# Attention layers on one core: norm and variance roots merged, table scaling and up-projection bias moved

**Trace summary.** One profiled execution on the slowest core, in us unless ns is written; L12 is line 12 of the kernel. 1 busy time (PEld: TensorE's weight loads), 2 busy tenths in 40 slices (PEclk: granted clock), 3 DMA queues, 4 the chain that ended last, 5 costly groups with the idle time before them and its releaser, 6 DMA issues.

```text
span 4158.4 us, 125270 instructions
## 1 busy us (share of the span) xinstructions
PE 3913.8 (94%) x48616; PEld 2733.6 (66%) x48616; DVE 3824.3 (92%) x4452; ACT 2616.3 (63%) x3972; POOL 2678.2 (64%) x4716
## 2 busy tenths in 40 slices
PE   7999999997999999999999999999999999999997
PEld 4666666664666666666666666666666666666665
DVE  5888888887899999999999999999999999999995
ACT  4666666653566666666666666666666666666663
POOL 5566565545676766667666766666766667676773
PEclk9999999999999999999999999999999999999999
DMA  5445445541000010000110001100011000010000
GB/s 138 95 95 101 95 94 102 97 89 41 24 18 16 15 33 28 18 16 16 30 30 19 15 16 31 29 16 19 16 31 29 16 18 16 21 39 19 16 15 15
DMA packets 342442, 165.10 MB, mean 40 GB/s; under 512 B 114240, under 2 KB 337472, under 8 KB 341184
## 3 DMA queue, kind: packets, MB, share of 16 engines
q1 hardware_dynamic: 342208, 161.99, 17.5%
HBM read 115.67 MB, written 33.69 MB: 36 GB/s over the span
## 4 chain that ended last, share of the span: by engine, by line
PE 47%; DVE 38%; issue 10%; ACT 3%; POOL 1%; DVEq 0%; DMA 0%; ACTq 0%; SPq 0%; POOLq 0%
PE ps L1277 8%; PE ps L1050 8%; PE ps L1207 7%; DVE t L911 6%; DVE t L913 6%; PE ps L1334 4%; DVE ss L970 4%; PE ps L1056 4%; PE ps L1230 4%; DVE qn L1015 3%; PE ps L1113 3%; DVE den L958 3%; DVE kpad L825 3%; PE ps L1078 2%; ACT y L726 2%
## 5 line engine op out<-in xcount | busy, mean ns | idle before, releaser
L630 POOL TENSOR_TENSOR pn<-es,rden 128x1024 f32<-128x1024 f32 x192 | 367.2, 1912 | 647.1 <-DVE rden L960 647.1
L726 ACT ACTIVATE y<-ps 128x1024 f32<-128x1024 f32 x384 | 372.2, 1021 | 549.0 <-PE ps L1207 549.0
L634 POOL TENSOR_TENSOR t<-t 128x1024 f32<-128x1024 f32 x192 | 454.3, 2366 | 71.3 <-DVE t L913 71.1
L678 ACT ACTIVATE t<-ps,amx 128x512 f32<-128x512 f32 x512 | 347.5, 688 | 225.6 <-DVE amx L817 225.6
L911 DVE TENSOR_TENSOR t<-ps,tabl 128x1024 f32<-128x1024 f32 x384 | 466.7, 1215 | 7.5 <-ACT sq L751 4.4
L913 DVE TENSOR_TENSOR t<-ps,tabl 128x1024 f32<-128x1024 f32 x384 | 465.7, 1213 | 0.0
L636 POOL TENSOR_TENSOR t<-t 128x1024 f32<-128x1024 f32 x192 | 454.2, 2366 | 4.5 <-DVE t L913 4.5
L1015 DVE TENSOR_TENSOR qn<-t,rn 128x2048 f32<-128x2048 f32 x192 | 438.4, 2283 | 7.2 <-POOL rn L399 7.2
L970 DVE TENSOR_REDUCE ss<-sq 128x32 f32<-128x2048 f32 x192 | 436.6, 2274 | 0.0
L1056 PEld LDWEIGHTS ps<-cst,qn 128*128 128x128 f32 x3072 | 350.8, 142 | 123.6 <-DVE qn L1015 61.4
L817 DVE TENSOR_REDUCE amx<-ps 128x2 f32<-128x1024 f32 x256 | 310.8, 1214 | 110.4 <-PE ps L1078 110.3
(11 more groups left out here) (134 smaller groups left out, 8301.2 us busy)
## 6 DMA issues: line engine op xcount, KB each, us to landing
wm<-values_dram SPq DMA_DIRECT2D x128, 256.0 KB, 4.9
y<-values_dram SPq DMA_DIRECT2D x128, 256.0 KB, 4.8
values_dram<-qT SPq DMA_DIRECT2D x64, 256.0 KB, 2.4
tokens_dram<-x SPq DMA_DIRECT2D x96, 128.0 KB
xs<-tokens_dram SPq DMA_DIRECT2D x192, 64.0 KB, 1.8
xw<-tokens_dram SPq DMA_DIRECT2D x192, 64.0 KB, 1.9
xsh<-x SPq DMA_DIRECT2D x48, 128.0 KB
xsh<-x SPq DMA_DIRECT2D x48, 127.0 KB
```

Source lines behind the costliest of these rows:

```text
L634: nc.gpsimd.tensor_tensor(t1[:, 0:INNER], t1[:, 0:INNER], t2[:, 0:INNER], ALU.add).then_inc(l_rotq, 1)
L726: return act.activation(y[:].rearrange("p h (w q) -> p w h q", w=NW)[:, 2 * half:2 * half + 2], src.rearrange("p (w h q) -> p w h q", w=2, ...
```

**Timings so far.**

| what | value |
|---|---|
| time, median of 3 | 4156.19 us (4153.36 to 4157.89) |
| the profiled execution: time, span | 4160.24 us, 4158.4 us |
| busy: PE, DVE, ACT, POOL | 3913.8, 3824.3, 2616.3, 2678.2 us |
| chain that ended last | PE 47%, DVE 38%, issue 10%, ACT 3% |
| idle of DVE before `qn` (L1015), for the root on POOL | 7.2 us in 192 turns |
| root in one turn c=1: guess L979 starts, last of the twelve steps ends | 2605.69, 2609.80 us |
| means and variances L920 to L925 in the same turn | 2605.79 to 2607.08 us |
| small operations L928 and L930 on the variances | 0.17 and 0.20 us each |
| one step of the root: 128x32, 128x4 | 0.25, 0.20 us |
| PE before L1207, waiting for the transposition `pT` (L986), from 1250 us to the end | 87.8 us in 107 waits |
| shortest, median, longest L977 | 0.184, 0.248, 1.935 us |
| shortest, median, longest L901 | 0.410, 0.419, 2.125 us |
| granted TensorE clock | 0.989 |

**Reference program.**

```python
for i in range(DEPTH):                                     # DEPTH = 6
    x = attn_layer(shift_tokens(x), Wqkv[i], q_scale[i], k_scale[i], Wo[i]) + x
    x = ffn_layer(shift_tokens(x), ln_g[i], ln_b[i], W1[i], b1[i], W2[i], b2[i]) + x

# attn_layer: 16 heads of 64, windows of 32 queries over 64 keys
q = l2norm(q) * qs;  k = l2norm(k) * ksc
q = q * cos * scale + rotate_half(q) * sin * scale
k = k * cos * inv + rotate_half(k) * sin * inv
out = local_attention(q, k, v)

# ffn_layer
mu = x.mean(-1, keepdims=True)
var = ((x - mu) ** 2).mean(-1, keepdims=True)
xn = (x - mu) / jnp.sqrt(var + 1e-05) * g + bln
a, gate = jnp.split(xn @ W1 + b1, 2, -1)
return a * jax.nn.gelu(gate, approximate=False) @ W2 + b2
```

**Change tried.** One root takes the place of two. `ss`, `rn` and `rt` grow from 32 to 36 columns; the last four hold the variances, scaled to suit the same constants. In turns c=1 VectorE takes the statistics ahead of the sum of squares L970, one guess covers both, and GpSimd runs twelve steps over 36 columns (in all turns, though only c=1 needs the last four). The two products then wait for `l_qn`, the end of the normalisation, where they had followed the second root at once. The tables are scaled at the end of turn b=7, c=0. The up bias goes to columns of `ps_b`, in the bank of the output product `ps_o`; TensorE makes it ahead of that product, VectorE adds it right behind `pT`, and TensorE waits for it only ahead of the window products; the scaling of `w1s` stays where it was.

```diff
@@ -138,12 +138,12 @@
         qks = sb("qks", [P, 2, DH])
         mask = sb("mask", [P, H // 2, KEYS], BF16)
         msel = sb("msel", [P, 2, P], BF16)
-        ss = sb("ss", [P, 2 * H])
+        ss = sb("ss", [P, 2 * H + NU])
         c15 = sb("c15", [P, 2 * H])
-        root_const = sb("root_const", [P, len(ROOT_CONSTS), 2 * H])
+        root_const = sb("root_const", [P, len(ROOT_CONSTS), 2 * H + NU])
         floor_const = sb("floor_const", [P, 2 * H])
-        rn = sb("rn", [P, 2 * H])
-        rt = sb("rt", [P, 2 * H])
+        rn = sb("rn", [P, 2 * H + NU])
+        rt = sb("rt", [P, 2 * H + NU])
         mx = sb("mx", [P, H])
         den = sb("den", [P, H])
         rden = sb("rden", [P, H])
...
@@ -555,8 +554,9 @@
             for k, value in enumerate(ROOT_CONSTS):
                 nc.gpsimd.memset(root_const[:, k], value).then_inc(s_avg, 1)
             nc.gpsimd.memset(floor_const[:], NORM_FLOOR).then_inc(s_avg, 1)
+            nc.gpsimd.memset(ss[:], 1.0).then_inc(s_avg, 1)
             nc.gpsimd.memset(ones, 1.0).then_inc(s_avg, 1)
-            pool.wait_ge(s_avg, 3 + len(ROOT_CONSTS))
+            pool.wait_ge(s_avg, 4 + len(ROOT_CONSTS))
 
             def token_root(b):
 
...
@@ -635,18 +635,21 @@
                     pool.wait_ge(l_rk, t + 4)
                     nc.gpsimd.tensor_tensor(t1[:, INNER:2 * INNER], t1[:, INNER:2 * INNER], t2[:, INNER:2 * INNER],
                                             ALU.add).then_inc(l_rotk, 1)
-                    pool.wait_ge(l_gs, t + 4)
-                    newton(pool, l_rs, t + 3, rn[:], ss[:], rt[:], scaled=True)
+                roots = t + 4 if s.has(3) else L * NBLK + 1 + (s.static and s.b == NB)
+                if s.has(3) or c == 1 and s.ffn(1):
+                    pool.wait_ge(l_gs, roots)
+                    newton(pool, l_rs, roots - 1, rn[:], ss[:], rt[:], scaled=True)
                 if c == 1 and s.ffn(1):
                     n = s.f1
-                    pool.wait_ge(f_gs, n + 1)
-                    newton(pool, f_rs, n, frn[:], fhalf[:], frt[:])
+                    pool.wait_ge(f_mv, n + 1)
                     past(pool, f_xt, n)
+                    if s.has(3):
+                        pool.wait_ge(l_qn, t + 4)
                     nc.gpsimd.tensor_tensor(heads(fnt, NU), xsh[:], agg[:, :, 0:1].to_broadcast([P, NU, DIM]),
                                             ALU.subtract).then_inc(f_dv, 1)
                     pool.wait_ge(f_dv, n + 1)
-                    pool.wait_ge(f_rs, (n + 1) * RS_POOL)
-                    nc.gpsimd.tensor_tensor(heads(fnt, NU), heads(fnt, NU), frn[:].unsqueeze(2).to_broadcast([P, NU, DIM]),
+                    pool.wait_ge(l_rs, roots * RS_POOL)
+                    nc.gpsimd.tensor_tensor(heads(fnt, NU), heads(fnt, NU), rn[:, 2 * H:].unsqueeze(2).to_broadcast([P, NU, DIM]),
                                             ALU.mult).then_inc(f_xn, 1)
 
             layers(pool, turn)
...
@@ -924,11 +927,10 @@
                 for k in range(NU):
                     stat = nc.vector.bn_aggr(agg[:, k], st[:, k])
                 stat.then_inc(f_mv, 1)
+
+            def join_variances(n):
                 dve.wait_ge(f_mv, n + 1)
-                nc.vector.tensor_scalar(fhalf[:], agg[:, :, 1], EPS, 0.5, ALU.add, ALU.mult).then_inc(f_hv, 1)
-                dve.wait_ge(f_hv, n + 1)
-                nc.vector.tensor_scalar(frn[:].bitcast(I32), fhalf[:].bitcast(I32), -0.5, float(0x5F3759DF - (1 << 22)),
-                                        ALU.mult, ALU.add).then_inc(f_gs, 1)
+                nc.vector.tensor_scalar(ss[:, 2 * H:], agg[:, :, 1], EPS, ROOT_SCALE * ROOT_SCALE, ALU.add, ALU.mult).then_inc(f_hv, 1)
 
             def gate(n, c):
                 dve.wait_ge(f_g, n * NC + (c + 1))
...
@@ -939,16 +941,20 @@
 
             def ffn_bias(l):
 
+                past(dve, f_u, l * NB * NC)
+                dve.wait_ge(f_b, l + 1)
+                for half in range(2):
+                    c0 = half * NC
+                    nc.vector.tensor_tensor(b1s[:, c0:c0 + NC - 1], sm[:, 2 + c0:1 + c0 + NC], ps_b[:, c0:c0 + NC - 1], ALU.add)
+                    last = nc.vector.tensor_tensor(b1s[0:CH[-1], c0 + NC - 1:c0 + NC], sm[0:CH[-1], 1 + c0 + NC:2 + c0 + NC],
+                                                   ps_b[0:CH[-1], c0 + NC - 1:c0 + NC], ALU.add)
+                last.then_inc(f_bs, 1)
+
+            def ffn_scale(l):
+
                 dve.wait_ge(s_w1, (l + 1) * 32)
                 past(dve, f_u, l * NB * NC)
                 nc.vector.tensor_scalar(w1s[:], w1[:], sm[:, 0:1], None, ALU.mult).then_inc(f_w, 1)
-                dve.wait_ge(f_b, l + 1)
-                for half in range(2):
-                    c0 = half * NC
-                    nc.vector.tensor_tensor(b1s[:, c0:c0 + NC - 1], sm[:, 2 + c0:1 + c0 + NC], ps_x[:, c0:c0 + NC - 1], ALU.add)
-                    last = nc.vector.tensor_tensor(b1s[0:CH[-1], c0 + NC - 1:c0 + NC], sm[0:CH[-1], 1 + c0 + NC:2 + c0 + NC],
-                                                   ps_x[0:CH[-1], c0 + NC - 1:c0 + NC], ALU.add)
-                last.then_inc(f_bs, 1)
                 dve.wait_ge(f_bs, l + 1)
 
             def turn(s):
...
@@ -958,8 +964,6 @@
                     nc.vector.tensor_reduce(den[:], heads(es[:], H), X, ALU.add).then_inc(l_den, 1)
                     dve.wait_ge(l_den, t + 2)
                     nc.vector.reciprocal(rden[:], den[:]).then_inc(l_rd, 1)
-                if s.turn_of(NB - 1, 1) and not s.last:
-                    scale_tables(s.l + 1)
                 if s.has(3):
                     u = (c + 3) % NU
                     dve.wait_ge(l_sqq, t + 4)
...
@@ -967,24 +971,34 @@
                     rotate(0, u, pool3, l_rq)
                     dve.wait_ge(l_sqk, t + 4)
                     rotate(1, u, pool1, l_rk)
-                    nc.vector.tensor_reduce(ss[:], heads(sq[:], 2 * H), X, ALU.add).then_inc(l_ss, 1)
+                if c == 1 and s.ffn(1):
+                    statistics(s.f1)
+                if s.has(3):
+                    nc.vector.tensor_reduce(ss[:, 0:2 * H], heads(sq[:], 2 * H), X, ALU.add).then_inc(l_ss, 1)
                 if s.has(0):
                     dve.wait_ge(l_o, t + 1)
                     xb = x[:, bass.ds((s.b * NU + c) * DIM, DIM)]
                     nc.vector.tensor_tensor(xb, xb, ps_o, ALU.add).then_inc(l_x, 1)
+                if c == 1 and s.ffn(1):
+                    join_variances(s.f1)
                 if s.has(3):
                     dve.wait_ge(l_ss, t + 4)
-                    nc.vector.tensor_tensor(ss[:], ss[:], floor_const[:], ALU.max).then_inc(l_fl, 1)
+                    nc.vector.tensor_tensor(ss[:, 0:2 * H], ss[:, 0:2 * H], floor_const[:], ALU.max).then_inc(l_fl, 1)
                     dve.wait_ge(l_fl, t + 4)
+                if c == 1 and s.ffn(1):
+                    dve.wait_ge(f_hv, s.f1 + 1)
+                if c == 2 and s.ffn(1):
+                    dve.wait_ge(f_xn, s.f1 + 1)
+                if s.has(3) or c == 1 and s.ffn(1):
                     nc.vector.tensor_scalar(rn[:].bitcast(I32), ss[:].bitcast(I32), -0.5, float(0x5F3759DF),
                                             ALU.mult, ALU.add).then_inc(l_gs, 1)
-                if c == 1 and s.ffn(1):
-                    statistics(s.f1)
                 if s.has(1):
                     dve.wait_ge(l_p, t + 2)
                     past(dve, l_y, t + 1)
                     nc.vector.transpose(pT[:].rearrange("p n h q -> p n h q"),
                                         pn[:].rearrange("p (h n k) -> p n h k", h=H, n=2)).then_inc(l_pT, 1)
+                if s.turn_of(1, 1):
+                    ffn_bias(s.l)
                 if c == 0 and s.ffn(2):
                     gate(s.f2, 2)
                 if c == 1 and s.ffn(2):
...
@@ -997,7 +1011,7 @@
                         dve.wait_ge(s_accr, 16)
                         nc.vector.tensor_tensor(xb, xb, wm[:, bass.ds(s.batch(-2) * SEQ, SEQ)], ALU.add).then_inc(s_fin, 1)
                 if s.turn_of(1, 1):
-                    ffn_bias(s.l)
+                    ffn_scale(s.l)
                 if c >= 2 and s.ffn(1):
                     gate(s.f1, c - 2)
                 if s.has(2):
...
@@ -1013,11 +1027,13 @@
                     dve.wait_ge(l_rotk, t + 4)
                     past(dve, l_tk, t + 3)
                     nc.vector.tensor_tensor(heads(qn[:], 2 * H), heads(t1, 2 * H),
-                                            rn[:].unsqueeze(2).to_broadcast([P, 2 * H, DH]), ALU.mult).then_inc(l_qn, 1)
+                                            rn[:, 0:2 * H].unsqueeze(2).to_broadcast([P, 2 * H, DH]), ALU.mult).then_inc(l_qn, 1)
+                if s.turn_of(NB - 1, 0) and not s.last:
+                    scale_tables(s.l + 1)
 
             dve.wait_ge(s_tb, 16)
             scale_tables(0)
-            dve.wait_ge(s_avg, 3 + len(ROOT_CONSTS))
+            dve.wait_ge(s_avg, 4 + len(ROOT_CONSTS))
             layers(dve, turn)
 
 
...
```

(12 more changed lines are left out.)

**Forecast.** VectorE and TensorE were taken as both nearly full, so VectorE's losses ahead of pT move the end. Gains of 36, 9, 16 and 7 us less 4 us charged make 64 us: 4092 us predicted, range 4070 to 4122.

**After the run.** Change in run time: -2.2%.

| what | before | after |
|---|---|---|
| time, median | 4157.04 us (4 runs) | 4064.82 us (4063.03 to 4065.45, 4 runs) |
| ratio after to before | | 0.9778, 95% interval 0.9761 to 0.9795 |
| span of the profiled execution | 4158.4 us | 4063.6 us |
| busy: PE, DVE, POOL | 3913.8, 3824.3, 2678.2 us | 3898.9, 3765.7, 2512.1 us |
| granted TensorE clock | 0.989 | 0.992 |

The account below looks back on a forecast made before the run.

Parts of the forecast that it names:

- Turn c=2: In turns c=2, VectorE's small maximum is held less by GpSimd's addition: about 0.85 us in 46 turns, 36 us gained.
- Turn c=1: In turns c=1, VectorE loses one small operation: 0.2 us in 48 turns, 9 us gained.
- The wider, later root: GpSimd's root, 1.6 us later and four columns wider, should barely delay the normalisation; 4 us charged in all.
- The way to a slower kernel: Normalisation waits for the root 1.6 us per c=1 turn, 0.1 us in others: 90 us lost, 4185 us; slower 0.05.
- The up bias: TensorE's wait of 3.22 us for the bias leaves VectorE idle 2.82 us; removed in six layers, 16 us gained.
- The tables: Scaling the tables took 8 us too long; at the end of c=0 GpSimd is idle, so 7 us return.

**Why the kernel became faster, and why by more than was predicted.**

The main cause is the merged root with the two products behind the normalisation. With it alone the kernel took 4109.48 us, a ratio of 0.9877, which is 51 of the 92 us. Some 32 us of that came in the turns c=2, where an operation of VectorE is held by GpSimd for a shorter time, and 15 us in the turns c=1. (A turn handles one block of 128 tokens, b is its batch and c its place in the batch.) The moved bias alone gave 29 us (4131.24 us, ratio 0.9931), the moved tables alone 2 to 10 us (4154.56 us, ratio 0.9985). The product of the three ratios is 0.9794, that of the whole 0.9778 (0.9761 to 0.9795): the parts nearly add up. The prediction had the direction right, but its sum of 64 us fell 28 us short, and the measured 4064.82 us lies below its range of 4070 to 4122 us. The largest misses are the order of the small operations in the turns c=1 (11 us) and TensorE's clock behind the wait for the bias (10 us).

**Turn c=2, forecast 0.85 us in each, 36 us: right.** The prediction said that a 0.25 us operation of VectorE (the maximum of the squared norms and a floor) took 1.63 us since GpSimd was in an addition, and that GpSimd would come there about 1 us sooner without its second root. After the change the operation took 0.69 us, and the turn 15.54 us where it took 16.51. Why the second root kept the products so long can be seen before the change: one of its steps, 0.20 us elsewhere, met the normalisation, which had started 0.15 us ahead of it, and took 2.19 us:

```profile
2611.70 2.19 POOL L399 TENSOR_TENSOR frn<-frn,frt 128x4 f32<-128x4 f32 x1
```

So the products had come behind the normalisation anyway, with four more steps ahead of them. That VectorE and GpSimd hold each other off was tried directly: with the products started beside the normalisation, one of them began 0.08 us ahead of it, and the normalisation took 3.11 us, not 2.28, while the maximum fell to 0.25 us. The Trainium skill, SBUF — State Buffer, section "Who interferes with whom", states that a VectorE instruction with two SBUF inputs contends with a GpSimd instruction that reads SBUF. By that rule the two products cost VectorE least where VectorE has nothing with two SBUF inputs; the traces agree, since beside the reduction, the reciprocal and the rotation, which reads one input from PSUM, they took 1.04 us each and held nothing up.

**Turn c=1, forecast 0.2 us in each, 9 us: this step failed in its size.** The prediction took out one small operation at its duration. The turn fell by 0.44 us, from 16.94 to 16.50. The cost was not the operation but the waits of each small one for the one before. Before the change the timeline (start, duration) reads

```profile
2606.80 0.28 DVE L925 BATCH_NORM_AGGREGATE agg<-st 128x2 f32<-128x6 f32 x3
...
2607.11 0.17 DVE L928 TENSOR_SCALAR fhalf<-agg 128x4 f32<-128x4 f32 x1
...
2607.32 0.20 DVE L930 TENSOR_SCALAR frn<-fhalf 128x4 int32<-128x4 int32 x1
2607.44 1.23 DVE L986 STREAM_TRANSPOSE pT<-pn 128x1024 f32<-128x1024 f32 x1
```

and after it

```profile
2743.35 0.28 DVE L981 TENSOR_TENSOR x<-x,ps 128x128 f32 x1
2743.54 0.16 DVE L933 TENSOR_SCALAR ss<-agg 128x4 f32<-128x4 f32 x1
2743.61 0.18 DVE L986 TENSOR_TENSOR ss<-ss,floor_const 128x32 f32<-128x32 f32 x1
2743.83 0.18 DVE L993 TENSOR_SCALAR rn<-ss 128x36 int32<-128x36 int32 x1
2743.93 1.24 DVE L998 STREAM_TRANSPOSE pT<-pn 128x1024 f32<-128x1024 f32 x1
```

In these rows an operation that waits for the one before it starts 0.21 or 0.22 us behind that one's start; one that doesn't wait starts, after the change, 0.07 us (L986), 0.10 us (L998) or 0.19 us (L933) behind it, before that one has ended. Before, both operations on the variances waited, and the first stood behind the end of the aggregation. Now the only one left stands among operations that it doesn't wait for. With nothing changed but the order of these operations, and both operations and both roots kept, the same turn fell by 0.32 us (the turn behind it, where GpSimd still held VectorE, then rose by 0.28 us; in the whole change GpSimd comes earlier, and both turns fell). So about three quarters of the 0.44 us is order; this kernel's missing 0.24 us in some 46 turns is 11 us.

**The wider, later root, charged with 4 us: too much.** The prediction held that the root would still end under VectorE's other work. It ended 0.03 us ahead of the normalisation, whose waiting for the root rose from 7.2 to 7.8 us in the whole run, and the turns c=0 and c=3 stayed at 15.10 and 15.09 us. The way to a slower kernel that the prediction named, 1.6 us of waiting in each c=1 turn, did not come about.

**The up bias, forecast 2.82 us in each of six layers, 16 us: this step failed, for a part was left out.** The prediction took VectorE's 2.82 us of idle time behind TensorE's wait of 3.2 us, read in one layer, as that of all six. VectorE was idle there for 4.84 us in three layers, 3.57 us in one and 2.82 us in two. The turns with the bias and behind it lost 27 us when it was moved alone. With four unread products in TensorE's wait, the bias left where it was and VectorE idle for 2.73 us, these turns lost 10 us: that is what the clock cost, and the other 17 us are the wait that was forecast. In layer 1 before the change the 64 score products behind the wait took 3.64 us, against 1.95 us in layer 3, and the granted clock was 0.85 over 23 us around them, against 1.00. The Trainium skill, TensorE: Matmul & The Clock Gate, section "Part 1: The HAM clock gate", states that a clock gate halves TensorE's 2.4 GHz by how busy it has lately been; the run with the four products agrees, as the work alone kept the clock at 1.00. The turn that the prediction read lay in a layer where the clock held. In another execution with this part of the kernel unchanged, the same turn of that layer took 22.13 us and not 20.59, so the short idle time read there was partly chance.

**The tables, forecast 7 us: right within what was measured**, 2 to 10 us when moved alone; in the trace of that run the turns around them lost 10.9 us. VectorE's second and third small products had taken 2.46 us together, beside GpSimd's softmax product; at the end of the turn before they took 0.76 us.

**What the parts give only together.** The turn behind the tables took 16.73 us before, 16.41 us with the root alone, 16.50 us with the tables alone and 15.54 us with both. The root's gain there was largely lost while the tables' turn still left TensorE idle and the clock fell behind it (in layer 0 it was 0.95 over 35 us before the change and with the root alone, 1.00 after the change; in layer 3 with the root alone the turn took 15.54 us). By the traces that is 3 to 4 us of the 28. The remaining few us of the difference between the parts and the whole are within the intervals and are left open.

**What to carry to other kernels.**

Price a small operation in a chain by the distance between starts, not by its duration, and look first for independent work to put between it and the one before: here that took 0.32 us off one turn with nothing removed. Then look what paces the next turn, since there GpSimd gave 0.28 us of it back. When an operation on VectorE is several times as long as its median, look which GpSimd operation ends just before it does, and move GpSimd's work to a stretch where VectorE reads one SBUF operand. When TensorE waits a few microseconds, compare the durations of its next products over all repetitions with the usual ones: here a wait priced at 17 us from one repetition cost 27 us over six.

**What the runs showed of the hardware.**

- A VectorE operation with two SBUF inputs and a GpSimd operation on SBUF that met held each other off in both directions, and in the profile the held one shows as a longer duration: 3.11 us for 2.28 (VectorE, started 0.08 us behind), 2.88 us for 1.04 and 2.19 us for 0.20 (GpSimd), 1.95 us for 0.25 (VectorE).
- TensorE's clock fell to 1.2 GHz behind some waits of 3.2 us and not behind others of the same length in the same run: scores of 3.64 us in layer 1 and 1.95 us in layer 3. In another execution, with this part of the kernel unchanged, it fell in layer 3 too, behind a wait of 3.58 us (scores of 3.16 us).
- A 128x384 float32 product in a row of equal ones took 0.67 us (eight in 5.33 us).
